# Counting sort in a graph network kernel: one-hots in eight pieces, places for 16 columns at a time, the first linear stage inside the sort loop

**Profile.** How to read it: one execution, slowest core, us unless ns; L and a number is a source line. 1 busy time by engine, 2 the same in 40 slices (tenths; PEclk the granted TensorE clock), 3 DMA queues, 4 the chain that set the end, 5 groups by cost and what they waited for, 6 DMA issues and landing times. The chain is left out here.

```text
span 5538.3 us, 121087 instructions
## 1 busy us (share of the span) xinstructions
PE 4843.7 (87%) x44054; PEld 4203.9 (76%) x44055; DVE 4454.0 (80%) x10502; ACT 2093.2 (38%) x3285; POOL 1821.0 (33%) x1792
## 2 busy tenths in 40 slices
PE   6788888888888887699996899999969999997998
PEld 5566666666666666576664899999969999986888
DVE  7777777777777778699896899999976666667998
ACT  2111111111111111355553233333328888874776
POOL 0677777777777777100000222222210000000000
PEclk9999999999999999899997999999979999997999
DMA  2100000000000000222221000000003333320000
GB/s 88 27 2 2 2 2 2 2 2 2 2 2 2 2 2 2 108 115 112 111 111 62 2 2 2 2 2 2 2 4 109 97 97 97 98 79 2 8 8 11
DMA packets 145181, 191.13 MB, mean 35 GB/s; under 512 B 61017, under 2 KB 113957, under 8 KB 144546
## 3 DMA queue, kind: packets, MB, share of 16 engines
q1 hardware_dynamic: 93570, 179.66, 10.0%
q0 software_dynamic: 50176, 3.31, 1.0%
q10 hardware_dynamic: 1056, 2.86, 0.2%
HBM read 92.47 MB, written 93.22 MB: 34 GB/s over the span
## 5 line engine op out<-in xcount | busy, mean ns | idle before, releaser
L622 POOL DMA_INDIRECT records<-terms,idx x1568 | 1565.7, 999 | 508.8 <-issue 491.4
L1615 ACT ACTIVATE gC<-qC 128x768 fp32r<-128x768 f32 (+3 forms) x1176 | 965.5, 821 | 798.6 <-PE qC L1656 632.8
L448 DVE SCALAR_TENSOR_TENSOR junk<-pK,key,earlier 128x128 f32<-128x128 f32 (+3 forms) x1568 | 769.1, 546 | 35.3 <-issue 33.2
L534 PE MATMUL pG<-run,hT 49*128 49x98 f32 x3136 | 793.4, 432 | 0.0
L77 DVE TENSOR_TENSOR g<-iota_b,recs 128x768 bf16<-128x768 bf16 (+1 forms) x1176 | 624.8, 561 | 173.2 <-PE qC L1660 166.9
L584 ACT ACTIVATE run<-pR 49x49 f32<-49x49 f32 x392 | 80.9, 206 | 1806.2 <-PE pT L512 1806.2
L534 PEld LDWEIGHTS pG<-run,hT 49*128 49x128 f32 x3136 | 697.1, 324 | 71.0 <-issue 71.0
L1762 PE MATMUL qO<-Xr,gC 128*128 128x258 f32 (+1 forms) x4802 | 741.8, 291 | 9.2 <-ACT gC L1615 9.2
L508 PE MATMUL pK<-ident_b,ts_b 128*128 128x128 bf16 x1572 | 379.7, 297 | 321.8 <-DVE junk L448 319.9
L1762 PEld LDWEIGHTS qO<-Xr,gC 128*128 128x128 f32 x4802 | 627.7, 190 | 14.6 <-ACT gC L1615 12.0
L1762 PE MATMUL qO<-A,gC 128*128 128x132 f32 x4802 | 626.5, 281 | 0.0
(11 more groups left out here) (317 smaller groups left out, 7665.9 us busy)
## 6 DMA issues: line engine op xcount, KB each, us to landing
sl_f<-tables SPq DMA_DIRECT2D x343, 192.0 KB, 2.4
tables<-ring SPq DMA_DIRECT2D x147, 384.0 KB, 2.3
records<-terms,idx POOLq DMA_INDIRECT x1568, 2.1
tables<-ring SPq DMA_DIRECT2D x49, 416.0 KB, 2.4
sl_f<-tables SPq DMA_DIRECT2D x49, 224.0 KB, 2.5
records<-null SPq DMA_DIRECT2D x31, 256.0 KB, 9.7
recs<-records SPq DMA_DIRECT2D x1, 4866.0 KB, 15.6
B<-in_x SPq DMA_DIRECT2D x1, 2744.0 KB
```

Of the source, the lines that this page charges most:

```text
L448: ins = v.scalar_tensor_tensor(out=junk[:, w % 2, k, 0:(k + 1) * P], in0=pK[w % 2][:, 0:(k + 1) * P], scalar=key[:, bass.ds(g * GROUP + co ...
L534: mm = pe.matmul(pG[w % 2][:, k * 2 * NT:(k + 1) * 2 * NT], hT[:, w % 2, k, :], run[:, w % 2, :, :].rearrange("p a b -> p (a b)"), start=T ...
L622: gp.indirect_dma_start(rec_d, bass.IndirectOffsetOnAxis(ap=idx[:, k:k + 1], axis=0), rec[:, k, :], None).then_inc(s_sent[g % 2], 16)
L1615: act.activation(Cs[:, u % 2, 0:n, :], pC[u % 2][:, 0:n, :], ACT.Copy).then_inc(s_cs, 1)
```

**Old kernel.**

- median of 3 runs: 5533.6 us (5532.27 to 5545.22)
- the profiled execution's own time: 5540.41 us
- its span: 5538.3 us
- granted TensorE clock, mean: 0.972
- busy: TensorE, VectorE, ScalarE, GpSimd: 4843.7, 4454.0, 2093.2, 1821.0 us
- scatters of records (L622), 1568: 1565.7 us busy, 508.8 us idle before them
- rank operations (L448), 1568: 769.1 us busy
- prod (L453), 392: 221.1 us busy, 295.9 us idle before them, on pG
- linear projections: behind the loop, on TensorE, VectorE and ScalarE

**Reference program.**

```python
edge_index = jnp.stack([src, dst])
x = _layernorm(x + _L0_gnn_ref(x, edge_index, edge_type_64, ...))   # relation layer
x = _layernorm(x + _L1_gnn_ref(x, src, dst, edge_weight, ...))      # attention
x = _layernorm(x + _L2_gnn_ref(x, edge_index, edge_type_2, ...))    # two message types
x = _layernorm(x + _L3_gnn_ref(x, edge_index, W, b))                # degree-normalized
# in _L0_gnn_ref:
msg = (node_states[src] + rel_vec) @ W_msg.T + b_msg
agg = jax.ops.segment_sum(msg, dst, num_segments=n_nodes)
agg = agg / jnp.maximum(deg, 1.0)[:, None]
return node_states @ W_self.T + b_self + agg
```

**Modification.** The first two blocks become one, in which edge loads are split by semaphore, the type bytes are left for later, the tile copy of the source goes to ScalarE, and the weights and x are loaded. In the sort loop the one-hots of the next group are written in eight pieces behind the first three quads, with the type bytes of the group behind the last piece; places are made once in a group, for 16 columns (the last eight of the group before and the first eight of this one, in a ring); and one node tile of the linear stage is done in every two groups. GpSimd sends 16 scatters for one semaphore step.

```diff
-            own = sb("own", [P, COLS], F32, c1)
+            own = sb("own", [P, GROUP // 2 + COLS], F32, c1)
+            ety2 = sb("ety2", [P, COLS + GROUP], I32, c1)
+            ety64 = sb("ety64", [P, COLS + GROUP], I32, c1)
...
                 @block.scalar
                 def _(act):
                     act.wait_ge(pads, 5)
+                    act.wait_ge(ends[0], LOAD)
+                    act.wait_ge(ends[1], LOAD)
                     for tl, name in ((ety2, "edge_type_2"), (ety64, "edge_type_64"), (ew, "edge_weight")):
                         load_edges(act, tl, name, loads)
 
+                    act.wait_ge(placed, 1)
+                    act.wait_ge(prep, PADDED)
+                    act.activation(ts_p[:, 0:COLS, :], twice(esrc[:, :], COLS), ACT.Copy).then_inc(tiled, 1)
+                    act.activation(key[:, 0:COLS], esrc[:, :], ACT.Copy, scale=64.0).then_inc(filled, 1)
+                    act.activation(own[:, GROUP // 2:], esrc[:, :], ACT.Copy, scale=float(NT * P)).then_inc(filled, 1)
+                    act.activation(ts64_b[:, 0:COLS], esrc[:, :], ACT.Copy, scale=64.0).then_inc(filled, 1)
+                    act.wait_ge(placed, 2)
+                    act.activation(td_b[:, 0:COLS], edst[:, :], ACT.Copy)
+                    act.activation(rec_h[:, 0:COLS, H_SL:H_SL + 2], twice(psrc[:, :], COLS), ACT.Copy)
+                    act.activation(rec_h[:, 0:COLS, H_DL:H_DL + 2], twice(pdst[:, :], COLS), ACT.Copy)
+                    act.activation(rec_8[:, 0:COLS, B_TS], esrc[:, :], ACT.Copy)
+                    act.activation(rec_8[:, 0:COLS, B_TD], edst[:, :], ACT.Copy)
+                    act.wait_ge(w_turned, 3)
+                    act.activation(WT[:, :, :].rearrange("p w n -> p (w n)"), pW[:, 0:2 * P], ACT.Copy)
+                    act.activation(relT[:, :], pW[:, 2 * P:2 * P + REL], ACT.Copy)
+                    act.wait_ge(loads, 3 * LOAD)
+                    act.activation(rec[:, 0:COLS, F_W], ew[:, :], ACT.Copy)
...
                 @block.sync
                 def _(sp):
 
                     sp.wait_ge(pads, 5)
-                    for tl, name in ((esrc, "src"), (edst, "dst")):
-                        load_edges(sp, tl, name, ends)
-
+                    for tl, name, done in ((esrc, "src", ends[0]), (edst, "dst", ends[1])):
+                        load_edges(sp, tl, name, done)
+
+                    for j, w in enumerate(("L0_gnn_W_msg", "L0_gnn_W_self")):
+                        sp.dma_start(wnat[:, j, :], t[w]).then_inc(s_load, 16)
+                    sp.dma_start(wnat[0:REL, 2, :], t["L0_gnn_rel_emb"]).then_inc(s_load, 16)
+                    for j, w in enumerate(("L0_gnn_b_msg", "L0_gnn_b_self")):
+                        sp.dma_start(bias[:, j, :], t[w].rearrange("(a n) -> a n", a=1).broadcast_to([P, P])).then_inc(s_load, 16)
                     sp.wait_ge(null_ok, 2)
+                    sp.wait_ge(ends[0], LOAD)
+                    sp.wait_ge(ends[1], LOAD)
...
+                    last = P - 1
+                    assert 0 < N - last * NT < NT
+                    sp.wait_ge(s_pad, 1)
+                    for a, b in by_sixteens(last):
+                        sp.dma_start(B[a:b, :, :], t["x"][a * NT:b * NT, :].rearrange("(p t) d -> p t d", t=NT)).then_inc(s_xin, 16)
+                    sp.dma_start(B[last:P, 0:N - last * NT, :], t["x"][last * NT:N, :].rearrange("(p t) d -> p t d", p=P - last)).then_inc(s_xin, 16)
...
+                    v.wait_ge(ends[0], LOAD)
                     place_and_tile(psrc, esrc)
-                    link(v.tensor_copy(ts_p[:, 0:COLS, :], twice(esrc[:, :], COLS)))
+                    v.wait_ge(ends[1], LOAD)
                     place_and_tile(pdst, edst)
+                    v.wait_ge(placed, 2)
                     link(v.tensor_copy(td_p[:, 0:COLS, :], twice(edst[:, :], COLS)))
+                    v.wait_ge(tiled, 1)
...
-                        v.wait_ge(loads, 3 * LOAD)
-                        v.tensor_scalar(rec_8[:, 0:COLS, B_TYPE], ety2[:, :], 0.0, None, ALU.not_equal)
-                        v.tensor_scalar(rec_8[:, 0:COLS, B_REL], ety64[:, :], 0.0, float(REL - 1), ALU.max, ALU.min)
-                        v.wait_ge(filled, 3)
-                        v.tensor_tensor(key[:, 0:COLS], key[:, 0:COLS], edst[:, :], ALU.add)
-                        v.scalar_tensor_tensor(out=own[:, :], in0=edst[:, :], scalar=float(P), in1=own[:, :], op0=ALU.mult, op1=ALU.add)
...
+                    def onehots(g_first, par):
+                        cols = bass.ds(g_first, GROUP)
+                        equal_both(v, h_tiles[:, par, :, :, :], tiles_p[:, cols, :, :].rearrange("p n k b -> p (n k) b"), GROUP, NTE).then_inc(hot, 1)
+
+                    with v.Fori(0, HN) as i:
+                        for par in range(2):
+
+                            v.wait_ge(counted, 2 * i + par + 1)
+                            onehots(i * 2 * GROUP + par * GROUP, par)
+
+                    v.wait_ge(loads, 3 * LOAD)
+                    v.wait_ge(filled, 3)
+                    v.tensor_tensor(key[:, 0:COLS], key[:, 0:COLS], edst[:, :], ALU.add)
+                    v.scalar_tensor_tensor(out=own[:, GROUP // 2:], in0=edst[:, :], scalar=float(P), in1=own[:, GROUP // 2:], op0=ALU.mult, op1=ALU.add)
...
-                rank = sb("rank", [P, 2, GROUP], F32, c2)
+                rank = sb("rank", [P, GROUP], F32, c2)
...
-                        def hot(g, par):
-
-                            cols = bass.ds(g * GROUP, GROUP)
-                            equal(v, hts[:, par, :, :], ts_p[:, cols, :], GROUP, NTE)
-                            equal(v, htd[:, par, :, 0:NTE], td_p[:, cols, :], GROUP, NTE)
-                            ins = equal(v, htd[:, par, :, NTE:NTE + P], rec_h[:, cols, H_SL:H_SL + 2], GROUP, P)
-                            ins.then_inc(s_hot, 1)
-
-                        def places(g, par, hf):
-
-                            h = 2 * g + hf
-                            mine = slice(hf * HALF, (hf + 1) * HALF)
-                            cols = bass.ds(g * GROUP + hf * HALF, HALF)
-                            v.wait_ge(s_base, (h + 1) * (HALF // QUAD) + 2)
+                        def hot(g, par, piece):
+
+                            def these(n, parts):
+                                w = GROUP // parts
+                                return slice(n * w, (n + 1) * w), bass.ds(g * GROUP + n * w, w), w
+
+                            if piece in (0, 1):
+                                o, codes = ((hts[:, par, :, :], ts_p), (htd[:, par, :, 0:NTE], td_p))[piece]
+                                for n in range(2):
+                                    at, cols, w = these(n, 2)
+                                    equal(v, o[:, at, :], codes[:, cols, :], w, NTE)
+                            for n in ((0,), (1,), (2, 3))[piece]:
+                                at, cols, w = these(n, 4)
+                                ins = equal(v, htd[:, par, at, NTE:NTE + P], rec_h[:, cols, H_SL:H_SL + 2], w, P)
+                            if piece == 2:
+                                ins.then_inc(s_hot, 1)
+                                cols = bass.ds(g * GROUP, GROUP)
+                                v.tensor_scalar(rec_8[:, cols, B_TYPE], ety2[:, cols], 0.0, None, ALU.not_equal)
+                                v.tensor_scalar(rec_8[:, cols, B_REL], ety64[:, cols], 0.0, float(REL - 1), ALU.max, ALU.min)
+
+                        def ring(col):
+
+                            return (col + HALF) % GROUP
+
+                        def places(h, base_steps, n, first):
+
+                            mine = slice(0, n)
+                            cols = bass.ds(first, n)
+                            v.wait_ge(s_base, base_steps)
...
-                        hot(0, 0)
+                        def linear(i, slot):
+
+                            def term(s):
+                                return X[:, bass.ds(i, 1), s, :].rearrange("p a d -> p (a d)")
+
+                            def done(n):
+                                v.wait_ge(s_lin, i * LIN + n + 1)
+
+                            own_x = B[:, bass.ds(i, 1), :].rearrange("p a d -> p (a d)")
+                            if slot == 4:
+                                v.wait_ge(s_y, i + 1)
+                                v.tensor_tensor(msg[:, :], pL[:, 1, :], bias[:, 0, :], ALU.add).then_inc(s_lin, 1)
+                                v.tensor_tensor(own_x, own_x, pL[:, 2, :], ALU.add).then_inc(s_lin, 1)
+                            if slot == 5:
+                                done(2)
+                                v.tensor_scalar(term(0), msg[:, :], 1.0, None, ALU.mult).then_inc(s_lin, 1)
+                            if slot == 6:
+                                done(3)
+                                v.tensor_tensor(msg[:, :], msg[:, :], term(0), ALU.subtract).then_inc(s_lin, 1)
+                                v.tensor_tensor(own_x, own_x, bias[:, 1, :], ALU.add).then_inc(s_lin, 1)
```

(135 more changed lines are left out.)

100 lines of the change are left out of this document (37 added, 63 removed).

**Estimate beforehand.** The sort loop, VectorE and TensorE in turns, was to bound: 98 x 21.3 = 2087 us, from 141 to 2228, plus 22 of last scatters: 2250 against 2229.2, +20, less 5 for overlaps. Forecast 5548 us, range 5490 to 5585.

**Outcome.** The edit saved 0.65% of the run time.

| | before | after |
|---|---|---|
| median | 5535.8 us (5532.3 to 5545.2) | 5501.8 us (5494.8 to 5507.0) |
| ratio | | 0.9935, 95% interval 0.9924 to 0.9946 |
| profiled span | 5538.3 us | 5495.7 us |
| prod, first to last start | 161.0 to 2149.2 us | 143.5 to 2161.8 us |
| scatters, first to last start | 169.2 to 2228.3 us | 152.5 to 2187.0 us |

The kernel became faster by 34 us. The forecast was 14 us slower. The columns of the two traces add up so: the loop starts 17.5 us earlier, is 30.1 us longer, and what lies between its last prod and the end of the sort shrinks from 90.9 to 28.4 us; the sort ends 49.9 us earlier, and the layers behind it take 7.2 us more. That leaves 42.6 us between the two traced executions; the medians, 34 us apart, are the measure.

A forecast was written before the change was run, and what follows sets the result against it.

The forecast's parts named there:

- two groups in 42.5 us: Sort loop: one group takes 20.3 us, every second one with projections and linear work 22.2, mean 21.3 against 20.5 before.
- every quad that TensorE bounds: Sort loop: two such quads of 4.2 us each follow the long turn of 11.9 in a group of 20.3 us.
- strongest alternative: Sort loop keeps up with the scatters at 20.6 us a group, GpSimd ends near 2180: 5485 us; faster had 0.27.
- gains nothing by itself: Linear stage after the loop ends on VectorE at 2221.4 us, hidden under the scatters, so removing it alone gains nothing.
- The stall of the scatters: GpSimd in the sort loop: about 1.0 us a group lost with each one-hot block, 0.3 to 0.5 in small pieces.
- the start: Ahead of the sort loop: type bytes moved, one block boundary gone, edges loaded first; about 15 us earlier.
- the gate: Sort: the loop of VectorE and TensorE in turns becomes the limit, 98 x 21.3 = 2087 us.
- one long turn: Sort loop: one turn waits for places for 16 columns and the last one-hot pieces, 11.9 us.

**Why the prediction was right or wrong.**

The prediction forecast 5548 us, most likely slower; the kernel took 5501.8, after 5535.8. The time lies inside the range (5490 to 5585), but that is the width of the range: the direction was wrong.

**Main cause of the gain.** The sort ends 37.5 us earlier in a pair of traces of one chip (2225.0, then 2187.5; spans 5526.3 and 5492.4 us). It adds up from three parts. The sort loop starts 18.1 us earlier (first prod 160.9, then 142.8). From the last prod to the end of the sort it was 73.0 us, with the linear stage in it, and is 26.0, which the last scatters take: 47.0 us less. The loop is 27.6 us longer (1991.1, then 2018.7). The layers then took 3.6 us more. That the loop, which now holds the linear work, is only 27.6 us longer is the clock's doing: at the lower clock throughout it would be some 55 us longer still (an estimate, 37 pairs of groups with a rise of the clock at 1.5 us), and the kernel slower.

The start is shown by itself: with the merged first block alone, and the type bytes still ahead of the loop, the first scatter came 12.6 us earlier and the kernel went from 5523.4 to 5510.6 us, with all of the change to 5496.5. So about half of the gain is this block's. The change there splits the waits for the edge loads, takes out a block boundary and gives a copy to ScalarE; which of these gives how much was not tested. The other half came with the rest of the change, and the linear stage is not shown to be its cause: with that stage put back behind the loop and all else as changed, the kernel took 5495.2 us, as fast as the whole change. Its loop was 7.8 us shorter than before and its tail 1.9.

**The failed step: two groups in 42.5 us.** The prediction took 4.2 us for every quad that TensorE bounds and summed 20.3 us for a group and 22.2 for one with the linear work. The sum was right where its ground was: in 12 of 48 pairs of groups TensorE stays at 1.2 GHz, and these take 42.3 to 42.5 us. In the other 36 the granted clock goes to 2.4 GHz for 6.8 us right behind the projections, and the pair takes 40.95. That is 36 x 1.5 = 54 us of loop that the prediction did not have; it forecast a loop of 2087 us, and from first to last prod it was 2018. The rest is small: pairs without a rise took 42.4 us in the mean, where 2087 us has 42.6, and the last quad is not in the 2018. The scatters were forecast to end at 2245 (2250 less 5) and ended at 2188, 57 us earlier. The cause was tested: with TensorE's part of the linear stage taken out, the clock never rose, and every pair took 41.1 to 41.5 us, longer than with the work. The prediction added TensorE work at the old price; here it partly paid for itself through the clock. Why 12 pairs with the same work had no rise stays open, and their number moves: 11, 12 and 19 of 48 in three traces with the same loop.

The prediction had the outcome as its strongest alternative: a loop of 20.6 us a group, scatters that end near 2180, 5485 us. The loop took 20.6 us a group and the last scatter came at 2187. It gave no mechanism for the 20.6.

**Half wrong: removing the linear stage "gains nothing by itself".** In the first trace of the kernel before, the scatters ended last (2229) and the linear stage just ahead (2221). That was one draw. In a second trace of the same program the scatters ended at 2195 and the linear stage at 2225. A stage that ends 8 us ahead of the last one holds the end as soon as the other shrinks. With the eight pieces alone put into the kernel before, the last scatter came at 2187, the linear stage held the end at 2213, and the time fell from 5526.0 to 5518.6 us. There the freed scatters gave nothing: the loop was 12 us shorter with the pieces, and the stage behind it ended that much earlier. So the stage was not hidden. But no gain in time from moving it was measured: inside the loop the sort ends 9.6 us earlier than with the stage behind it, and the layers took 9.0 us more.

**The stall of the scatters: right mechanism, wrong cure.** The prediction took it as about 1.0 us a group, for a scatter that meets VectorE's one-hots; its own pitch (1.313 less 1.265 us, for 16 scatters) makes 0.8, and what the scatters took beyond 0.96 us sums to 60 us, 0.6 a group. The mechanism is so; timeline of the kernel before:

```profile
1166.14 1.22 DVE L77 TENSOR_TENSOR htd<-iota_b,terms 128x2048 bf16<-128x2048 bf16 x1
1166.22 1.97 POOL L622 DMA_INDIRECT records<-terms,idx  x1 [0.30 <-issue]
```

A scatter that begins 0.08 us into the long one-hot operation takes 1.97 us instead of 0.96; those that begin 0.7 us into it take 1.31, those that begin at its end 0.96. The Trainium skill, page SBUF — State Buffer (Who interferes with whom), says that a VectorE instruction with two inputs in SBUF contends with a GpSimd instruction that reads SBUF. The trace agrees: the one-hots have both inputs there, and in the second trace of the kernel before the 62 scatters that began inside a prod operation with over 0.2 us of it to go took 0.96 us; prod has one of its inputs in PSUM.

But how many scatters are hit hangs on how they fall: 38 of nearly 2 us in one trace of the kernel before and 10 in the other, all begun in the first 0.21 us of the 1.22. With the one-hots put back into one block the changed kernel took 5485.5 us, ratio 0.9929, so the pieces carry none of the gain here.

**Missed: the end of the block.** Behind the last scatter GpSimd idled 10.84 us in the first trace before and 2.29 after. The prediction left both out. A small memset ahead of the scatters, put into the changed kernel, did not bring the longer idle back (2.29 us again); its cause stays open. It counts only where the scatters end last.

**Right:** the start (15 us forecast, 17.5 to 18.1 measured), that the loop and not the scatters becomes the gate, if by little (2018 us of loop against 1997 us for all scatters with their issue, the last one 25 us behind the last prod), and that places for 16 columns with the late one-hots make one long turn: 11.98 us (1009.64 to 1021.62), 11.9 forecast.

**Open:** the layers behind the sort took 3296 to 3305 us in the ten traces, of programs that are alike there: 3303 to 3305 in the two traces of the changed kernel and in those without TensorE's part and with the memset, 3296 to 3301 in the other six. That moves single comparisons by as much as most parts of this change, and it is not explained. Moving the linear stage into the loop brought the end of the sort 10 us forward against leaving it behind (2187.5, 2197.1), and no gain in time could be measured from it (ratios 0.9953 and 0.9943).

**What to carry to other kernels.**

Where two engines end within 10 us of each other, price both, and take a second trace before calling one of them hidden: a stall that hangs on phase can swap them. Work added to an engine with a clock gate should be priced at both levels, with the question of what the engine did just before; here 1.7 us of it (0.47 for the turn of x, 1.22 for the projections) in every two groups took a pair from 41.3 to 40.95 or 42.45 us. And put one part of a change back alone before crediting it: the part with the best mechanism, the one-hots in pieces, was worth nothing in the changed kernel.

**What the runs showed of the hardware.**

- The granted clock that the profile shows for the sort loop before is 1.00, though its key matmuls follow each other after 0.11 us, as those at 0.50 after; at 1.00 they follow after 0.06. The clock's record in that trace begins only at the end of the loop. Where the record begins ahead of it, as in the kernel before with the pieces, the loop stands at 0.50, with key matmuls at that same 0.11 us. So the means of 0.97 and 0.82 of before and after cannot be compared, and the pace is the better witness. The kernel before, then the one with the pieces:

```profile
200.00:2100.00 1900.00, 1595.35 (x8976) 1265.38 (x8976) 1499.76 (x5141) 256.07 (x748) 1442.37 (x1448) 1.00 0.03 2
200.00:2100.00 1900.00, 1600.49 (x9004) 1269.51 (x9002) 1551.15 (x5630) 257.23 (x750) 1432.47 (x1476) 0.50 0.03 2
```

- Indirect scatters of one column: 0.96 us and 0.30 us of issue, unless one meets a VectorE operation with both inputs in SBUF. It then takes up to the length of that operation more: 1.97 us at 1.22 us of one-hots, at most 1.30 us in the loop with pieces of 0.42 us and less, 1.48 us at 0.69 us of the linear stage behind the loop. A prod or a rank operation, with one input in PSUM, does not lengthen it.
- GpSimd's drain at the end of the sort block is 9.2 us in the four traces with waits for 8 scatters and 0.7 in the six with waits for 16, to within 0.01 us. Its cause stays open.
